# A LoRA residual layer: the contraction index dealt to the partitions in groups of four instead of two

## What was changed

One constant is changed, and with it every shape that depends on it. The number of contraction groups U = 8 / E goes from 4 to 2 (8 is the number of 128-deep contraction steps).

```diff
     KT = K // P
     KH = KT // 2
-    E = 2
+    E = 4
     U = KT // E
     UH = U // 2
     KJ = K // NQ
```

## The computation

```python
def ref(x, adapter_mapping, W, b, lora_As, lora_Bs):     # x 128x64x1024, W 1024x1024
    base_out = jnp.einsum('bti,oi->bto', x, W) + b
    A = lora_As[adapter_mapping]                         # 128 x 1024 x 16
    Bm = lora_Bs[adapter_mapping]                        # 128 x 16 x 1024
    lora_h = jnp.einsum('bti,bir->btr', x, A)
    lora_out = jnp.einsum('btr,bro->bto', lora_h, Bm)
    return x + base_out + lora_out * 2.0
```

## Where the time went without the edit

| | before |
|---|---|
| time, median of 3 | 727.32 us |
| the profiled execution's own time | 727.44 us |
| its span | 725.6 us |
| TensorE matmul (PE) busy | 717.0 us (99%) |
| TensorE weight load (PEld) busy | 667.0 us (92%) |
| VectorE (DVE) busy | 615.2 us (85%) |
| ScalarE (ACT) busy | 341.9 us (47%) |
| chain that ended last | PE 95%, DVE 2%, SPq 1%, DMA 1% |
| granted TensorE clock | 0.999 |
| DMA packets | 227816, of which 206931 under 512 bytes |

### Its profile

How to read it: one execution, slowest core, us unless ns; L and a number is a source line. 1 busy time by engine, 2 the same in 40 slices (tenths; PEclk the granted TensorE clock), 3 DMA queues, 4 the chain that set the end, 5 groups by cost and what they waited for, 6 DMA issues and landing times.

```text
span 725.6 us, 16199 instructions
## 1 busy us (share of the span) xinstructions
PE 717.0 (99%) x4623; PEld 667.0 (92%) x4623; DVE 615.2 (85%) x1035; ACT 341.9 (47%) x528; POOL 105.9 (15%) x149
## 2 busy tenths in 40 slices
PE   9899999999999999999999999999999999999997
PEld 8789999999999999999999999999999999999997
DVE  3999888889888888988888988888988888898875
ACT  4745444445444445544445554444545434554440
POOL 2701111111111101111101111101111110111110
PEclk9999999999999999999999999999999999999999
DMA  9538877878887787987787997778797678798653
GB/s 282 111 82 195 159 163 168 165 169 193 180 171 156 151 180 174 192 161 175 158 166 165 198 188 144 164 157 180 178 195 161 151 173 167 166 198 164 155 164 102
DMA packets 227816, 121.90 MB, mean 168 GB/s; under 512 B 206931, under 2 KB 207444, under 8 KB 227798
## 3 DMA queue, kind: packets, MB, share of 16 engines
q1 hardware_dynamic: 209794, 56.13, 38.8%
q0 software_dynamic: 18000, 65.54, 38.3%
q10 hardware_dynamic: 4, 0.01, 0.0%
HBM read 88.09 MB, written 33.55 MB: 168 GB/s over the span
## 4 chain that ended last, share of the span: by engine, by line
PE 95%; DVE 2%; SPq 1%; DMA 1%; ACT 0%; issue 0%; DVEq 0%
PE acc L739 18%; PE acc L736 18%; PE acc L733 18%; PE acc L721 12%; PE acc L723 12%; PE acc L725 12%; PE acc L772 2%; PE acc L767 2%; SPq L261 1%; DMA out_sb<-in_L_cond_W 1%; PE acc L829 1%; DVE TB_lo L674 0%; PE acc L819 0%; DVE TA_lo L674 0%; DVE TA_lo L526 0%
## 5 line engine op out<-in xcount | busy, mean ns | idle before, releaser
L736 PE MATMUL acc<-TA_lo,x_hi 128*128 128x272 f32 x1024 | 213.5, 290 | 0.0
L739 PE MATMUL acc<-TA_hi,x_lo 128*128 128x272 f32 x1024 | 213.2, 290 | 0.0
L733 PE MATMUL acc<-TA_hi,x_hi 128*128 128x272 f32 x1024 | 212.1, 288 | 1.0 <-DVE TB_lo L674 1.0
L733 PEld LDWEIGHTS acc<-TA_hi,x_hi 128*128 128x128 f32 x1024 | 169.8, 196 | 4.9 <-DVE TB_lo L674 1.5
L739 PEld LDWEIGHTS acc<-TA_hi,x_lo 128*128 128x128 f32 x1024 | 165.2, 196 | 0.0
L736 PEld LDWEIGHTS acc<-TA_lo,x_hi 128*128 128x128 f32 x1024 | 163.8, 195 | 0.0
L721 PE MATMUL acc<-TB_hi,x_hi 128*128 128x512 f32 x376 | 149.2, 397 | 0.0
L725 PE MATMUL acc<-TB_hi,x_lo 128*128 128x512 f32 x376 | 148.7, 396 | 0.0
L723 PE MATMUL acc<-TB_lo,x_hi 128*128 128x512 f32 x376 | 148.5, 395 | 0.0
L405 ACT ACTIVATE B_split<-B_raw 32x2048 fp32r<-32x2048 f32 x64 | 122.5, 1914 | 0.8
L391 ACT ACTIVATE x_hi<-x_turned 128x512 fp32r<-128x512 f32 x128 | 81.0, 633 | 68.1 <-PE acc L725 67.9
(11 more groups left out here) (87 smaller groups left out, 611.0 us busy)
## 6 DMA issues: line engine op xcount, KB each, us to landing
x_blk<-in_x SPq DMA_DIRECT2D x256, 128.0 KB, 5.8
out<-out_sb POOLq DMA_DIRECT2D x63, 512.0 KB, 3.7
out_sb<-in_x POOLq DMA_DIRECT2D x62, 512.0 KB, 6.1
A_raw<-in_L_cond_lora_As SPq DMA_DIRECT2D x128, 64.0 KB, 3.9
B_raw<-in_L_cond_lora_Bs SPq DMA_DIRECT2D x128, 64.0 KB, 2.1
W_lands<-in_L_cond_W SPq DMA_DIRECT2D x2, 1024.0 KB, 6.3
out_sb<-in_L_cond_W SPq DMA_DIRECT2D x1, 1024.0 KB, 5.4
held<-in_L_cond_W SPq DMA_DIRECT2D x1, 1024.0 KB, 8.8
```

The lines of the kernel that those rows point to most:

```text
L733: pe.matmul(acc[:, at + n, 0:width], left(x_hi, i, kt), columns(i, 0, kt, n), start=start, stop=False, skip_group_check=True)
L736: pe.matmul(acc[:, at + n, 0:width], left(x_hi, i, kt), columns(i, 1, kt, n), start=False, stop=False, skip_group_check=True)
L739: last = pe.matmul(acc[:, at + n, 0:width], left(x_lo, i, kt), columns(i, 0, kt, n), start=False, stop=kt == KH - 1, skip_group_check=True)
```

## Measured

The kernel now needs 47.5% more time.

| | before | after |
|---|---|---|
| time, median | 727.21 us (4 runs) | 1073.66 us (1073.44 to 1074.03, 4 runs) |
| ratio of after to before | | 1.4751, 95% interval 1.4729 to 1.4773 |
| span of the profiled execution | 725.6 us | 1071.8 us |
| weight load (PEld) busy | 667.0 us (92%) | 1061.3 us (99%) |
| VectorE busy | 615.2 us (85%) | 665.2 us (62%) |

The account below looks back on a forecast made before the run. The kernel was taken as bound by TensorE, PE busy 99% of the span. 727 + 49 (272-column matmuls) + 2 (W transposes) - 2 (DMA) = 776, say 775 us, range 723 to 900.

Parts of the forecast that it names:

- the price of the load: Weight loads of the 272-column matmuls: 16 bytes instead of 8 adds 16 ns each, 3072 x 16 = 49 us.
- The reading that the load already set the 126 ns: 272-column matmuls and W transposes: the strided load, not streaming, sets their 126 ns, so a longer load goes straight in.
- The W transposes at the start: TensorE's 128-column transposes of W, whose weights are also read at the wider step: they add 2 us.
- The DMA gain of 2 us: Start of the kernel: half as many x pieces shorten the eight x issues holding back the last two W loads, 2 us.
- That VectorE would stay off the path: VectorE's transposes, 1226 ns each, may even double, 77 us; with 110 us idle this should mostly stay off the path.
- The slow side that was named: Short matmuls: a load that lost half its rate would cost some 100 ns each and pass 1000 us.

## Looking back

### Why the prediction was wrong: the load was hidden before, so its price could not be read from its duration

The direction was right, the size was not: 775 us was forecast, in a range of 723 to 900, and 1073.66 us was measured.

**What happened.** The change lets TensorE read its stationary operand, the weights, with its 128 columns 16 bytes apart instead of 8. Such a load takes 233 ns. Before, a 272-column matmul took 126 ns and the next load ran hidden behind it; now the load is the longer of the two and sets the pace: 234 ns for each of 3072 matmuls, 329 of the 346 us of span. With that read alone at the new step, and the DMA pieces and VectorE's transposes as before, the kernel took 1062.49 us; with the full change but the weights of the products laid out packed, 749.95 us. The 512-column matmuls (233 ns) are just long enough to hide the load, and the 256-column matmuls in the same kernel, whose weights were always packed, kept 0.23 to 0.24 us for two.

**The step that failed: the price of the load.** The prediction compared two recorded durations of a load, 196 ns with a step of 8 bytes and 189 packed, and extended the 7 to 8 ns to 16 ns for the change; the measured price is 107 ns a matmul. How long a load holds its path only shows where it sets the pace. In three kernels that change only the step of this read (885.90, 1062.49 and 1095.22 us; in the last, one product of seven stays at 16 bytes) that is 177 ns at a step of 12 bytes, 233 at 16 and 242 at 32: 1.82 to 1.84 ns for each 16-byte piece of a row that the 128 weights touch (96 pieces at 12 bytes, 128 at 16, and still 128 at 32, but for 8 ns). By the same rate 64 pieces, the step of 8 bytes, are an estimated 117 ns: just under the 126 ns of the matmul. By that estimate the kernel stood near the edge, and doubling the pieces was paid nearly in full.

Why then did 8 bytes cost only 7 ns over packed? Loads are recorded 87 to 96 ns longer than their pace (264 for 177, 329 for 233, 338 for 242). Taken off the recorded 189, that leaves an estimated 93 to 102 ns for a packed load, far above the 58 that its 32 pieces would give. So the packed load may stand on a floor of its own, and from packed to 8 bytes the slope may have been read across the bend, where the load had only begun to go by pieces. This is argued from the durations and not shown. The same subtraction gives 100 to 109 ns at 8 bytes, where the pieces give 117, so one of the two fails there; and no run made a packed load set the pace: the 256-column matmuls at 115 ns, two in a row, only bound it.

The Trainium skill's page "SBUF — State Buffer" has, in its note on SBUF cachelines, lines of 16 bytes, of which at least two hits each are wanted for full bandwidth, and names a stride of 4 fp32 as free. The traces agree on the unit of 16 bytes (12 to 16 bytes cost in proportion to it, 32 little more); they differ on what is free, since 3 floats already take a load to 177 ns and 4 to 233, and there the measurement decides. The Trainium skill's page "TensorE: Matmul & The Clock Gate" puts a load at its columns over 1.2 in ns, by which 128 columns are an estimated 107 ns (section on LDWEIGHTS). That fits the bound of 115 ns on the packed load; at a step of 16 bytes the measured 233 decides.

**The reading that the load already set the 126 ns.** The prediction took it from a 128-column transpose of W and a 272-column matmul both taking 126 ns. It was a coincidence: with packed weights the 272-column matmul still takes 125.5 ns. The trace of the kernel before had a row against it, the 256-column matmuls of the last window, whose weights are also 8 bytes apart (chain of waits: start us, us, what):

```profile
718.19 2.90 PE acc L819 x24
```

The same group in the kernel that differs only in packed weights:

```profile
710.76 2.89 PE acc L820 x24
```

That is 121 ns each in both, so a load at 8 bytes takes at most 121 ns and was hidden behind 126. So the conclusion that any longer load goes straight into the short matmuls did not follow: the load had at least 5 ns of slack, and 16 ns more would have cost at most some 11 ns a matmul. That the direction came out was in part luck. Beside the 107 ns measured, this error is small.

**The W transposes at the start** were put at 2 us. At the step of 16 bytes they take the time of such a load too, 231 ns each instead of 126, and move the first product from 32.3 to 44.4 us.

**The DMA gain of 2 us**, from x loads in half as many pieces at the start, came at its place: the last of these loads was issued 2.1 us earlier. It was lost at once, since the W transposes were now what the start waited for.

**That VectorE would stay off the path** with slower transposes of x held in the changed kernel, though they went from 1226 to 2040 ns, 51 us in all: VectorE is busy 62% of the span. But it held only because TensorE was slower. With packed weights and transposes as slow (two of 1074 ns) VectorE made 23% of the chain of waits, and TensorE waited 12.0 us for hT, the LoRA operand that VectorE makes in every window; with packed weights and transposes of 1225 ns it waited 1.7. VectorE's 110 us of idle time before were not free time at the right place.

**The slow side that was named**, a load at half its rate, some 100 ns a short matmul and over 1000 us, is what happened: 107 ns and 1073.66 us. It was left outside the range on the strength of the 7 to 8 ns, which did not bear on it.

### What to carry to other kernels

A duration of something hidden doesn't tell how near it is to coming out: before a change to a hidden load, compare its own pace, from a place where it sets the pace or from a run that makes it do so, with the matmul that hides it. Short matmuls with a load each can only afford weights that lie close together; here 8 bytes apart were hidden behind 272 columns, 12 were not, and 512 columns hid 16. Where larger DMA pieces want an interleaved order, undo it in a pass that is made anyway (here the transpose's output), and price that pass on its own engine too: here even so the kernel took 749.95 us, 3% more than before the change.

### What the runs showed that was not expected

The time of a load that sets the pace goes with the 16-byte pieces touched, 177 ns at 96 pieces and 233 at 128, and hardly grows from there to a step of 32 bytes (242). VectorE's transpose of 1024 floats goes from 1226 to 2040 ns when its step, in reading and writing, goes from 8 to 16 bytes, and reading with that step is enough for it: with a packed write its two halves take 2 x 1074. And weights packed instead of 8 bytes apart made 512-column matmuls, whose load was hidden with 100 ns to spare, 2% faster (227.5 against 233 ns); the kernel with that alone took 719.05 us instead of 727.40, and the cause wasn't found. With the full change but packed weights, a wait of TensorE of 3.4 us was followed by a granted clock of 0.50 over the next 5 us, in which a 512-column matmul took 0.43 us instead of 0.23.
